# Second layer's attention: the next stage's norm moved to other turns, the last turn's transposes put among tile 8's sums

**Profiler page.** The page is one execution under the profiler, slowest core; times in us unless marked ns, Lnnn a source line. Parts: engine busy times, 40 slices in busy tenths (PEclk is TensorE's granted clock), DMA queues, the critical chain, the costliest instruction groups (busy, mean ns, idle before and its releaser), DMA issues. The chain is left out here.

```text
span 1682.4 us, 30760 instructions
## 1 busy us (share of the span) xinstructions
PE 1577.4 (94%) x10259; PEld 1094.3 (65%) x10260; DVE 935.5 (56%) x1847; ACT 940.9 (56%) x1458; POOL 441.1 (26%) x492
## 2 busy tenths in 40 slices
PE   6989999999999989999899999999679989997998
PEld 5833333333333348987778888888468978995887
DVE  6725655655644646778433333333365665676885
ACT  5679999999999964444222222222253336344332
POOL 0101121222111113556222222222242204002665
PEclk9989999999999999999999999999899989998999
DMA  7893746747715049214721111111302020000001
GB/s 238 209 254 101 181 166 158 178 162 166 146 38 91 20 132 348 98 66 140 267 73 53 50 50 50 50 50 50 128 26 76 26 76 1 1 1 4 26 35 41
DMA packets 88103, 169.40 MB, mean 101 GB/s; under 512 B 13588, under 2 KB 47892, under 8 KB 84852
## 3 DMA queue, kind: packets, MB, share of 16 engines
q1 hardware_dynamic: 80716, 146.83, 31.0%
q0 software_dynamic: 7152, 21.01, 3.8%
q10 hardware_dynamic: 128, 0.13, 0.1%
HBM read 96.67 MB, written 71.26 MB: 100 GB/s over the span
## 5 line engine op out<-in xcount | busy, mean ns | idle before, releaser
L983 PE MATMUL ps_o<-probs,V 128*17 128x512 f32 (+3 forms) x2560 | 294.3, 536 | 3.1 <-POOL probs L854 2.4
L854 POOL TENSOR_SCALAR_AFFINE_SELECT probs<-probs 128x512 f32<-128x512 f32 x128 | 94.8, 754 | 417.1 <-ACT probs L868 416.8
L868 ACT ACTIVATE probs<-ps_third 128x1024 f32<-128x1024 f32 x192 | 199.6, 1039 | 1.3 <-PE ps_third L966 1.3
L868 ACT ACTIVATE probs<-ps_second 128x1024 f32<-128x1024 f32 (+1 forms) x192 | 199.0, 1036 | 1.6 <-PE ps_second L966 0.7
L868 ACT ACTIVATE probs<-ps_first 128x1024 f32<-128x1024 f32 (+1 forms) x192 | 188.7, 983 | 2.4 <-PE ps_first L966 1.9
L1803 DVE COPY slot_hT<-ps_hT 128x512 f32<-128x512 f32 x71 | 49.1, 692 | 195.6 <-PE ps_hT L1845 195.6
L1853 PE MATMUL ps_slot_y<-we_out,slot_hT 128*128 x568 | 134.8, 380 | 2.7 <-issue 1.8
L2395 POOL TENSOR_TENSOR h_lo<-h,h_hi 128x512 fp32r<-128x512 f32 x64 | 89.4, 1415 | 170.1 <-DVE h L2437 170.1
L1764 POOL DMA_INDIRECT routed_rows<-slot_y,home_row x71 | 69.3, 977 | 169.4 <-ACT slot_y L1783 164.8
L1853 PEld LDWEIGHTS ps_slot_y<-we_out,slot_hT 128*128 128x128 f32 x568 | 102.4, 190 | 14.9 <-issue 3.9
L2272 ACT ACTIVATE probs<-ps_s,neg_row_max 128x512 f32<-128x512 f32 (+2 forms) x80 | 49.5, 624 | 101.1 <-DVE neg_row_max L2213 101.1
(11 more groups left out here) (321 smaller groups left out, 4167.4 us busy)
## 6 DMA issues: line engine op xcount, KB each, us to landing
weight_parts<-weight_hi SPq DMA_DIRECT2D x20, 512.0 KB, 4.4
weight_parts<-weight_lo SPq DMA_DIRECT2D x20, 512.0 KB, 5.1
we_hi<-weight_parts SPq DMA_DIRECT2D x19, 512.0 KB, 5.3
we_lo<-weight_parts SPq DMA_DIRECT2D x19, 512.0 KB, 13.7
slot_rows<-slots_in SPq DMA_DIRECT2D x71, 128.5 KB, 2.0
qk_parts<-qk_hi SPq DMA_DIRECT2D x32, 256.0 KB, 4.7
qk_parts<-qk_lo SPq DMA_DIRECT2D x32, 256.0 KB, 5.3
we_hi<-attended_parts SPq DMA_DIRECT2D x16, 512.0 KB, 7.4
```

What stands on the lines that cost most here:

```text
L854: pool.affine_select(out=block_of, in_=block_of, compare_op=ALU.is_ge, fill=0.0, base=0, pattern=[[0, HG], [1, P]], channel_multiplier=-1) ...
L868: act.activation(out, score_block(s, parts, off), ACT.Exp).then_inc(exp_ok, 1)
L983: last = pe.matmul(ps_o[32 * h:32 * h + DH + 1, s % 2, off:BT], k["V"][:, group, SEQ_TILES * b + t, h, :], probs[:, at % PROB_BUFS, h, off ...
```

**Timings so far.**

| | us |
|---|---|
| median of three runs | 1687.82 |
| lowest, highest | 1684.13, 1688.02 |
| the profiled execution's own time | 1684.5 |
| its span in the trace | 1682.4 |
| TensorE busy in the span | 1577.4 (94%) |
| VectorE busy | 935.5 (56%) |
| ScalarE busy | 940.9 (56%) |
| GpSimd busy | 441.1 (26%) |

**Computes.**

```python
# x = x + _L1_attn_ref(_layernorm(x)), then x = x + _L1_ffn_ref(_layernorm(x), ...)
kv = x @ W.T
K, V = (kv[..., :d], kv[..., d:])
scores = jnp.einsum('bqd,bkd->bqk', x, K) + mask      # causal
attn = jax.nn.softmax(scores, axis=-1)
return x + jnp.einsum('bqk,bkd->bqd', attn, V)
```

**Change tried.** Measuring begins in turn 3 instead of 5 (turns 3 to 6 during the first sequence, turn 3 alone during the second), the square root is taken at the end of turn 7 instead of 9, and the scaling done in turn 8 instead of 10. TensorE transposes the two parts of the last turn between the sums of turn 10, and VectorE takes their low parts before it computes tile 8's result. ScalarE's order is the same except for the square root.

```diff
-MEASURE_AT, ROOT_AT, APPLY_AT = 5, len(TURNS) - 3, len(TURNS) - 2
+MEASURE_AT, ROOT_AT, APPLY_AT = 3, 7, 8
+CLOSING = len(TURNS) - 2
...
                 soften(0)
                 for p in range(len(TURNS)):
-                    for n in OF[p][:2]:
-                        lows(n)
-                    if p + 1 < len(TURNS):
+                    if p <= CLOSING:
+                        for n in OF[p][:2]:
+                            lows(n)
                         soften(p + 1)
-                    for n in OF[p][2:]:
-                        lows(n)
+                        for n in OF[p][2:]:
+                            lows(n)
+                    if p == CLOSING:
+                        for n in OF[p + 1]:
+                            lows(n)
                     if 0 <= p - MEASURE_AT < AHEAD:
                         if not b:
                             dve.wait_ge(summed, TOP_K * (p - MEASURE_AT + 1))
...
                 score(0)
                 for p in range(len(TURNS)):
-                    for n in OF[p][:2]:
-                        turn(n)
-                    if p + 1 < len(TURNS):
+                    if p <= CLOSING:
+                        for n in OF[p][:2]:
+                            turn(n)
                         score(p + 1)
                     for n in OF[p]:
                         weigh(n)
-                        if n + 2 in OF[p]:
+                        if n + 2 in OF[p] or (p == CLOSING and n + 2 in OF[p + 1]):
                             turn(n + 2)
```

**Outcome.** Run time stayed within half a per cent, down by 0.24%.

| | before | after |
|---|---|---|
| median of 20 runs each, us | 1683.59 | 1680.31 |
| lowest, highest, us | 1679.89, 1692.54 | 1675.00, 1687.56 |
| ratio after / before | | 0.9976, 95% interval 0.9965 to 0.9987 |
| the profiled execution's own time, us | 1684.5 | 1682.73 |
| its span, us | 1682.4 | 1680.6 |

The change makes the kernel 0.24% faster, 4.0 us by the ratio (2.2 to 5.9 us by its interval). The level itself also moved: the three runs of before that were known ahead of the change had a median of 1687.82 us, all twenty have 1683.59 us.

A forecast was written before the change was run, and what follows sets the result against it. The prediction took TensorE to bound the second layer's attention. It summed 1.0 + 0.1 + 2 x 0.7 = 2.5 us (0.15%) and put the likeliest time slightly below 1687.82 - 2.5, at 1684.7 us, range 1681.8 to 1688.0.

The forecast's parts named there:

- the price of the scaling in the second sequence: Second sequence, turn 8: 1.6 us of scaling beside weight rounding delays turn 10's maxima and exponentials, leaving 0.1 us gain there.
- the level from which the gain was taken off: Whole kernel: time before taken as 1687.82 us, median of three runs spread over 3.9 us; likeliest time put slightly lower.
- TensorE bounds this stage and idles in two places near each sequence's end: Second layer's attention: TensorE's sums run without idle time except 1.00 us starting turn 10 and 1.56 us in the last turn.
- The root costs 1.0 us at the start of turn 10: Turn 10's start: table load and root delay ScalarE's high-part copy; moving the root gains about 1.0 us in the first sequence.
- strongest way to the slower side: Second sequence: turn 8's scaling and earlier measuring add waits 2 us beyond the gains, plus a slow draw: 1689 us.
- The last turn gives 0.7 us per sequence: Tiles 1 and 0: moved scaling and earlier low parts shorten TensorE's 1.56 us wait, gaining 0.7 us for each sequence.
- Within 0.3% as the likeliest outcome: Whole kernel: chance 0.79 of a time within 0.3%, 0.18 of faster by more, 0.03 of slower by more.

**Why the prediction was wrong.**

The main cause of the gain is that ScalarE's square root, with the table load ahead of it, left the start of turn 10. With measuring and root moved and nothing else, the two sequences' attention takes 1.39 and 1.32 us less, 2.7 of the 3.8 us that the whole change saves. Moving the scaling too gives 0.58 and 0.54 us, which completes the 3.8 us. The split of the last turn, on top of that, gives 0.00 and -0.03 us, and the moved measuring alone 0.02 us in the first sequence and nothing in the second. (The second sequence's figures are taken against the trace with only the measuring moved, 118.41 us, because in the trace of before a slow clock lengthened that sequence by 1.30 us.)

Two steps failed: the price of the scaling in the second sequence, and the level from which the gain was taken off. Point by point:

- **TensorE bounds this stage and idles in two places near each sequence's end.** Right for these two places: the waits of 1.00 us (start of turn 10) and 1.5 us (last turn) are what changed. But a third wait, of 0.59 or 0.60 us, stands about 14 us behind each sequence's first score, in all six traces, and did not change.
- **The root costs 1.0 us at the start of turn 10.** Right in the mechanism, too small: 1.3 to 1.4 us. The 1.00 us of idle time that the trace gives for this wait is shorter than the distance that the wait opens. Between the last group of scores and the first sums lie 1.51 us with the root there and 0.33 us without.
- **In the second sequence only 0.1 us of this comes back.** This step failed: 1.32 us came back. The scaling in turn 8 was to move turn 10's first maximum 1.9 us later and its first exponential 1.3 us later, so late that TensorE's transposes would wait for it about as long as the root had cost. Counted from the sequence's first score, the first maximum came 1.04 us later (103.68 us after it, against 102.64 us with only the measuring moved), and the first exponential 0.24 us later (105.90 against 105.66 us). The scaling moved the work behind it in turn 8 by 1.5 us. Then two idle times of VectorE took the delay up: 0.34 us before the low parts of turn 9, and 0.67 us between the two maxima, where it used to wait for the second half of the scores. The forecast let the delay shrink by 0.6 us behind the first maximum (it shrank by 0.80 us), but ahead of it it put the delay at 1.9 us, more than the 1.6 us that it gave the scaling, and subtracted no idle time. TensorE's transposes had 0.6 us to spare behind the first exponential, so a delay of 0.24 us did not reach them: they start 106.94 us after the first score, against 106.96 us, and the scores behind them 0.07 us later. The second sequence gained nearly as much as the first, 1.83 us against 1.97 us. The forecast's strongest way to the slower side, new waits from the scaling in the crowded second sequence, did not come for the same reason.
- **The last turn gives 0.7 us per sequence.** The size is near (0.54 to 0.58 us), the reason was wrong in part, and part of the nearness is luck: the terms named (1.56 us less 0.65 us and 0.4 us that stay) make 0.5 us, not 0.7. With the scaling away and the order of before, the wait for the low parts falls from 1.5 to 0.82 us, and that gives the whole gain. The split turns these 0.82 us into 0.45 + 0.21 us and starts the sums 0.38 us earlier, but the sequence ends no sooner, since VectorE sets its end: after the change it works without a pause from the last low parts through the results of tiles 8, 1 and 0.

The last turn's VectorE rows in the timeline of after, first sequence:

```profile
1372.94 0.66 DVE L2219 TENSOR_TENSOR pT_lo<-ps_p,pT_hi 128x256 fp32r<-128x256 f32 x2 [1.36 <-ACT pT_hi L2285]
...
1373.97 0.48 DVE L2241 SCALAR_TENSOR_TENSOR X<-ps_o,inv_row_sum,X 128x256 f32<-128x256 f32 x1
...
1374.82 0.48 DVE L2241 SCALAR_TENSOR_TENSOR X<-ps_o,inv_row_sum,X 128x256 f32<-128x256 f32 x1
...
1375.66 0.48 DVE L2241 SCALAR_TENSOR_TENSOR X<-ps_o,inv_row_sum,X 128x256 f32<-128x256 f32 x1
```

The three results (L2241) follow each other every 0.85 us with no idle time before any. Tile 8's result went from ahead of the low parts to behind them, and there it fills a time in which VectorE would wait for TensorE: with the old order and the scaling away, VectorE idles 0.61 us before tile 1's result. Tile 1's result starts 115.14 us after the sequence's first score in both orders, and the next stage follows the last result by 1.13 us in both. Only with the scaling still in its old turn does the order matter, and then it harms: with the split alone TensorE waited 1.77 us for tile 8's result, and each sequence took 0.8 us longer.

- **The sum and the level.** The forecast gain of 2.5 us became 3.8 us in the traces and 4.0 us by the ratio. The likeliest time, 1684.7 us, was 4.4 us above the measured 1680.31 us, and the range's lower end of 1681.8 us was missed by 1.5 us. Most of this is the level, the second step that failed: the three runs known of before had a median of 1687.82 us, twenty runs give 1683.59 us, 4.2 us less. The forecast took off 0.6 us for this, though the lowest of the three runs, 1684.13 us, and the profiled run's 1684.5 us pointed lower. The other 3.6 us of the 4.4 us are this step's.
- **Within 0.3% as the likeliest outcome.** Right: 0.24% by the ratio, with an interval of 0.13% to 0.35%.

**What to carry to other kernels.**

A rare piece of work with a table load on either side (here one square root among exponentials) belongs at a place where its engine idles for longer than the load takes; look for the turn whose exponentials are finished long before the next copy is wanted. Here ScalarE had idled 1.34 us before turn 8's first copy; with the load (1.28 us) and the root there, that copy came 0.19 us later and TensorE waited for nothing. When a piece of work is moved to another place of an engine's queue, carry the delay along the chain and subtract each idle time that the chain has, from the place of the work on: 1.5 us of delay became 1.04 us over a gap of 0.34 us, and 0.24 us over a second one of 0.67 us. When a reordering shortens one wait, ask which engine's work of that stretch is unchanged in sum; if that engine is nearly full, the end does not move. A level taken from three runs can be off by more than the effect: here it was off by 4.2 us, for an effect of 4.0 us.

**What the runs showed of the hardware.**

The switch to the square root's table cost 1.28 us for the load and no more: the root started 0.01 us behind it, and the high parts' copies ran directly after the root, before the table of the exponential was loaded again. The second load (also 1.28 us) then ran while ScalarE waited anyway: it still idled 0.88 us before the next exponential. The Trainium skill, ScalarE: Activation LUTs, "What ACT_TABLE_LOAD costs", states about 1283 ns for the load, which the trace shows, and about 1380 ns of drain beside it for every switch to a different set; no such time lies beside either load in these traces, and the measurement decides. That copies need no load of their own agrees with the Trainium skill, ScalarE: Activation LUTs, "Table sets: the hidden batching unit", by which the cheap functions are in every set.

TensorE's granted clock fell to 1.2 GHz for about 3.5 us in one of six traces. In all six TensorE had idled the same 2.69 us at this place and then begun the same scores; in the one trace the clock fell about 1.0 us behind the first score, and this cost the execution 1.30 us (119.71 against 118.41 us). The Trainium skill, TensorE: Matmul & The Clock Gate, Part 1, says that the number of slow matmuls at a kernel's start varies from run to run of the same kernel; here such a difference was seen in the middle of a kernel, among six executions of kernels that differ in their order only. A difference of a microsecond between two single traces should be checked against the clock of its stretch before it is explained.
